# Self attention of a decoder layer: the third query/key transpose moved ahead of the third value product, and the sum behind that product moved behind the second pair of masked maxima

## The chip, the cores and the metric

The kernel runs on one core of a Trainium2 chip. It is one program for one decoder layer. The metric is device time in microseconds (us) of one launch. A core has five engines that run their own instruction streams and meet at semaphores: TensorE (PE: matmuls and transposes), VectorE (DVE), ScalarE (ACT), GpSimd (POOL) and SyncE (SP), which here only issues transfers.

## The reference, cut to what matters

The layer is self attention, cross attention and a layer of experts, each followed by a residual and a layer norm. The change is in self attention alone: 16 batch rows, 256 positions, width 512, 16 heads of 32.

```python
xn = (x - mu) * rsqrt(var + LN_EPS) * ln_gamma + ln_beta
q, k, v = heads(xn @ Wq + bq), heads(xn @ Wk + bk), heads(xn @ Wv + bv)
q, k = apply_rope(q), apply_rope(k)
scores = einsum('bhid,bhjd->bhij', q, k) / sqrt(D_HEAD)
scores = scores * mask + (1.0 - mask) * -1e9          # causal
out = einsum('bhij,bhjd->bhid', softmax(scores), v)
out = out.transpose(0, 2, 1, 3).reshape(B, L, D_MODEL) @ Wo + bo
x = _layernorm(x + (x + out))
```

## The kernel before, in words

Every product is made in three matmuls of float32r halves (high by high, high by low, low by high), so each tile that a product reads is first copied as its high half by ScalarE and then has its low half made by VectorE, as a subtraction.

Self attention is a software pipeline over the batch rows: `body(b)` holds the attention of row b, the end of row b-1 (steps whose names begin with p) and the beginning of row b+1 (steps whose names begin with n). Rows 1 to 14 run in a hardware loop, the others are written out. The order of the steps is written out by hand for each engine, in the lists `PE1`, `DVE1`, `ACT1` and `POOL1` (lines 91 to 106). The steps:

- `("S", g)`: scores of the four heads of group g (L677). VectorE takes the masked maxima in two pairs of heads (L564, parts 0 and 2), ScalarE the exponentials head by head (L478, parts 0 to 3).
- `("T", g, u)`: four 128x128 transposes of probabilities (L685), high half by ScalarE (L484), low half by VectorE (L574). TensorE waits for the exponentials of head u+1 (L682).
- `("V", g)`: the value product of group g (L655). ScalarE copies part of it (L513), VectorE adds the rest to that copy (L583); this sum is what the title means by the sum behind the value product. `("R", g)`: the transposed reciprocal sums (L719), with which VectorE scales (L589). `("ohi", g)`: the high half of the result by ScalarE (L523), the low half by GpSimd (L452).
- `("nproj", i)`: the query (i even) or key (i odd) projection of one half of the next row (L645), bias by VectorE (L607), rotation by GpSimd (L420, L423, L427). `("nturn", i)`: its four transposes (L707), high half by ScalarE (L498), low half by VectorE (L619).
- `("nval", 0)`, `("val", 1)`: the value projections (L645, bias L613). `("nz", j)`: transposes of the normed input (L693, L488, L601). `("py", t)`: the output projection (L645, L625).

Scores have four PSUM banks of their own. All other steps of TensorE share a ring of four banks (`RBANKS = 4`). A step takes the next bank in the order of `PE1`, and may start only when VectorE has finished with the step four places ahead of it; each VectorE step that frees a bank increments `r_dve`, so VectorE must free banks in the order in which TensorE takes them:

```python
if kind in RING1:
    ps = R_ps[ring.bank(step)]
    pe.wait_ge(s["r_dve"], ring.use(step))
```

In the stretch that the change touches, TensorE takes banks in the order nturn 0, nturn 1, V 2, R 2, nturn 2, nturn 3, nval 0, then the three T of group 3; so nval 0 needs the bank of V 2, and the first T of group 3 that of R 2. The next row goes on with `val 1`, `nz 0`, `nz 1`, `pV 3`, `pR 3` and `nproj 0`; the last of these waits for the low halves of both nz steps as well:

```python
if step == ("nproj", 0):
    pe.wait_ge(s["r_dve"], ring.freed(("nz", 1)))
```

The last row (b = 15) has none of the steps that begin with n. Behind it come the finishing steps, and only then does cross attention start.

Of the kernel before, what the change touches and what calls it, by code (L numbers as in the profile page):

```python
# [82 lines left out]
def turns_of(g):  # L83
    return [("T", g, u) for u in range(UNITS1)]


def parts_of(g, *js):
    return [("S", g, j) for j in js]
# [2 lines left out]
PE1 = ([("S", 0), ("val", 1), ("nz", 0), ("nz", 1), ("pV", 3), ("pR", 3), ("nproj", 0)] + turns_of(0)  # L91
       + [("S", 1), ("py", 0), ("py", 1), ("V", 0), ("R", 0), ("nproj", 1)] + turns_of(1)
       + [("S", 2), ("nproj", 2), ("V", 1), ("R", 1), ("nproj", 3)] + turns_of(2)
       + [("S", 3), ("nturn", 0), ("nturn", 1), ("V", 2), ("R", 2), ("nturn", 2), ("nturn", 3), ("nval", 0)] + turns_of(3))
DVE1 = (parts_of(0, 0, 2) + [("val", 1), ("nz", 0), ("nz", 1), ("pV", 3), ("pR", 3), ("nproj", 0), ("nstat", 2)] + turns_of(0) + [("rec", 0)]
        + parts_of(1, 0, 2) + [("py", 0), ("py", 1), ("pstat",), ("V", 0), ("R", 0), ("nproj", 1)] + turns_of(1) + [("rec", 1)]
        + parts_of(2, 0, 2) + [("nproj", 2), ("pnorm",), ("V", 1), ("R", 1), ("nproj", 3)] + turns_of(2) + [("rec", 2)]
        + parts_of(3, 0) + [("nturn", 0), ("nturn", 1), ("V", 2), ("R", 2)] + parts_of(3, 2) + [("nturn", 2), ("nturn", 3), ("nval", 0)]
        + turns_of(3) + [("rec", 3)])
ACT1 = (parts_of(0, 0, 1) + [("nz", 0), ("nz", 1)] + parts_of(0, 2) + [("pV", 3)] + parts_of(0, 3) + [("split", 0), ("pohi", 3), ("split", 1)] + turns_of(0)  # L100
        + [("spread", 0), ("nnorm", 2)] + parts_of(1, 0, 1, 2) + [("V", 0)] + parts_of(1, 3) + [("ohi", 0)] + turns_of(1)
        + [("spread", 1)] + parts_of(2, 0, 1, 2) + [("V", 1)] + parts_of(2, 3) + [("ohi", 1)] + turns_of(2)
        + [("spread", 2), ("nturn", 0), ("nturn", 1)] + parts_of(3, 0) + [("V", 2)] + parts_of(3, 1) + [("nturn", 2), ("nturn", 3)] + parts_of(3, 2)
        + [("ohi", 2)] + parts_of(3, 3) + turns_of(3) + [("spread", 3)])
POOL1 = [("base",), ("pohi", 3), ("split", 0), ("split", 1), ("nstat", 2), ("nproj", 0), ("pstat",), ("ohi", 0), ("nproj", 1), ("nproj", 2),
         ("nproj", 3), ("ohi", 1), ("ohi", 2)]

# [1711 lines left out]
```

## Time and profile before

| | |
|---|---|
| median of 3 runs | 3461.49 us (3460.51 to 3465.61) |
| the profiled execution's own time | 3466.59 us |
| its span in the profile | 3464.8 us |
| TensorE busy | 3319.6 us, 96% of the span |
| VectorE / ScalarE / GpSimd busy | 1802.8 / 1756.4 / 1247.4 us |
| mean granted TensorE clock | 0.979 of full speed |

The span is the time from the first to the last profiled instruction, and the execution's own time is 1.8 us longer. In a timeline row the two leading numbers are the start and the length in us; "x8" says that eight instructions are merged into the row; a bracket at the end gives how long the engine stood idle ahead of it and what released it. Matmuls overlap one another, so that the next one starts before the end of the one ahead of it.

### The profile page before, as it was taken

To read this page: it belongs to the slowest core of one execution; us is meant where nothing else is said; L and a number is where in the kernel's file an instruction comes from. 1 tells how busy PE (TensorE), PEld (TensorE's weight loads), DVE (VectorE), ACT (ScalarE), POOL (GpSimd) and SP (SyncE) were. 2 spreads that over 40 slices of the span, in tenths; PEclk is the share of its full clock that TensorE was granted. 3 is DMA by queue.
4 is the path that set the end of the run, shared out by engine and by line. 5 is a ranking of instruction groups with operands and counts; after the bars stand their busy time and mean duration, and the time that the engine had idled before them with its cause. 6 is when DMAs were issued, how large, how long until landed. Compare 5 with 4: busy or idle time off the path is not lost. (4 is left out here: it accounts for less than half of the span.)

```text
span 3464.8 us, 71201 instructions
## 1 busy us (share of the span) xinstructions
PE 3319.6 (96%) x23223; PEld 2965.4 (86%) x23223; DVE 1802.8 (52%) x4504; ACT 1756.4 (51%) x4492; POOL 1247.4 (36%) x1745
## 2 busy tenths in 40 slices
PE   5999999988999999999999599999999999999997
PEld 4888888877899998999889589899998889898987
DVE  4788888866666665666666432422233442424332
ACT  2777777766666665666666332422233442424331
POOL 3666666643444444444444201211111122122121
PEclk8999999989999999999999799999999999999999
DMA  2011111121100110101100321411122441414320
GB/s 87 25 36 36 36 36 36 36 110 62 44 30 36 42 42 30 36 30 42 42 30 25 110 72 49 151 54 52 54 96 97 145 151 54 145 54 151 121 78 38
DMA packets 97811, 225.87 MB, mean 65 GB/s; under 512 B 7776, under 2 KB 8032, under 8 KB 97760
## 3 DMA queue, kind: packets, MB, share of 16 engines
q1 hardware_dynamic: 83936, 174.89, 14.4%
q0 software_dynamic: 13824, 50.34, 4.1%
q8 instruction: 27, 0.44, 0.1%
q14 instruction: 24, 0.20, 0.0%
HBM read 165.40 MB, written 59.80 MB: 65 GB/s over the span
## 5 line engine op out<-in xcount | busy, mean ns | idle before, releaser
L1595 ACT ACTIVATE e_hf<-e_H,e_b1cur 128x256 f32<-128x256 f32 x512 | 214.6, 471 | 907.0 <-PE e_H L50 906.4
L48 PE MATMUL e_H<-e_xh,e_w1h 128*128 128x256 f32 x2048 | 583.0, 285 | 26.0 <-DVE e_xl L1683 13.0
L1658 DVE TENSOR_TENSOR e_hl<-e_hf,e_hh 128x512 fp32r<-128x512 f32 x256 | 165.8, 689 | 835.3 <-ACT e_hh L1601 835.3
L50 PE MATMUL e_H<-e_xh,e_w1l 128*128 128x256 f32 x2048 | 582.7, 285 | 0.0
L49 PE MATMUL e_H<-e_xl,e_w1h 128*128 128x256 f32 x2048 | 582.6, 284 | 0.0
L48 PEld LDWEIGHTS e_H<-e_xh,e_w1h 128*128 128x128 f32 x2048 | 396.0, 193 | 33.9 <-issue 15.9
L48 PE MATMUL e_Y<-e_w2h,e_hh 128*128 128x512 f32 x1024 | 401.0, 392 | 3.6 <-DVE e_hl L1658 3.1
L49 PE MATMUL e_Y<-e_w2l,e_hh 128*128 128x512 f32 x1024 | 400.5, 391 | 0.0
L49 PEld LDWEIGHTS e_H<-e_xl,e_w1h 128*128 128x128 f32 x2048 | 396.0, 193 | 4.6
L50 PE MATMUL e_Y<-e_w2h,e_hl 128*128 128x512 f32 x1024 | 398.8, 389 | 0.0
L50 PEld LDWEIGHTS e_H<-e_xh,e_w1l 128*128 128x128 f32 x2048 | 395.8, 193 | 0.0
L1054 ACT ACTIVATE c_probs<-c_probs,c_negmax 128x256 f32<-128x256 f32 x512 | 254.2, 498 | 111.9 <-DVE c_negmax L1108 111.9
L48 PE MATMUL c_R<-c_inTh,c_wh 128*128 128x256 f32 x1024 | 300.2, 293 | 2.1 <-DVE c_inTl L1131 2.0
L50 PE MATMUL c_R<-c_inTh,c_wl 128*128 128x256 f32 x1024 | 290.1, 283 | 0.0
L49 PE MATMUL c_R<-c_inTl,c_wh 128*128 128x256 f32 x1024 | 290.0, 283 | 0.0
L1004 POOL TENSOR_TENSOR c_rsum<-c_sums,c_minus 128x2 f32<-128x2 f32 x256 | 184.3, 720 | 258.2 <-ACT c_probs L1054 258.2
L1007 POOL TENSOR_SCALAR c_probs<-c_probs,c_rsum 128x256 f32<-128x256 f32 x512 | 240.3, 482 | 52.7 <-POOL c_rsum L1004 52.7
L1556 POOL DMA_DIRECT2D x<-e_acc x32 | 23.6, 737 | 649.4 <-DVE e_mv L1703 649.4
L478 ACT ACTIVATE a_probs<-a_probs,a_negmax 128x128 f32<-128x128 f32 (+1 forms) x512 | 227.1, 445 | 9.4 <-DVE a_negmax L564 4.7
L48 PEld LDWEIGHTS e_Y<-e_w2h,e_hh 128*128 128x128 f32 x1024 | 193.1, 189 | 40.9 <-DVE e_hl L1658 3.3
L50 PEld LDWEIGHTS e_Y<-e_w2h,e_hl 128*128 128x128 f32 x1024 | 192.7, 188 | 41.0
L49 PEld LDWEIGHTS e_Y<-e_w2l,e_hh 128*128 128x128 f32 x1024 | 193.2, 189 | 35.2
(213 smaller groups left out, 8449.7 us busy)
## 6 DMA issues: line engine op xcount, KB each, us to landing
e_raw<-in_L_ffn_W_dram SPq DMA_DIRECT2D x64, 1024.0 KB, 7.2
e_xraw<-x2T SPq DMA_DIRECT2D x32, 512.0 KB, 3.2
e_acc<-x POOLq DMA_DIRECT2D x32, 512.0 KB, 4.1
x<-e_acc POOLq DMA_DIRECT2D x32, 512.0 KB, 3.2
out_dram<-e_res POOLq DMA_DIRECT2D x32, 512.0 KB, 3.2
a_xs<-in_x_dram SPq DMA_DIRECT2D x17, 512.0 KB, 3.5
x<-c_acc SPq DMA_DIRECT2D x17, 512.0 KB, 2.8
x2T<-c_outT SPq DMA_DIRECT2D x17, 512.0 KB, 2.9
```

Of the source, the lines that this page charges most:

```text
L48: pe.matmul(out, sh, mh, start=first, stop=False)
L49: pe.matmul(out, sh, ml, start=False, stop=False)
L50: return pe.matmul(out, sl, mh, start=False, stop=last)
L478: last = act.activation(probs[:, j, S_COL[t]], probs[:, j, S_COL[t]], ACT.Exp, scale=-1.0, bias=negmax[:, t, j:j + 1], accum_out=sums[:, g ...
L1004: pool.tensor_tensor(rsum[:, j, :], sums[:, j, :], minus[:, :], ALU.pow).then_inc(s["own_pool"], 1)
L1007: last = pool.tensor_scalar(probs[j][:, t, :], probs[j][:, t, :], rsum[:, j, t:t + 1], 1.0, ALU.mult, ALU.mult)
L1054: last = act.activation(probs[j][:, t, :], probs[j][:, t, :], ACT.Exp, scale=-1.0, bias=negmax[:, j, t:t + 1], accum_out=sums[:, j, t:t + 1])
L1556: pool.dma_start(x2[b + 1].rearrange("(t p) d -> p t d", p=P), acc[:, :, :]).then_inc(s["acc_done"], 16)
L1595: last = act.activation(hf[j][:, a, :], H_ps[2 * (c % 2) + j][:, a * L:(a + 1) * L], ACT.Gelu, bias=b1cur[:, FT * c + 2 * j + a:FT * c + 2 ...
L1658: dve.tensor_tensor(hl[c % 2][:, 2 * j:2 * j + 2, :], hf[j][:, :, :], fp(hh[c % 2][:, 2 * j:2 * j + 2, :]), ALU.subtract).then_inc(s["h_lo ...
```

## The change

It reorders steps in three of the four hand-written lists, and adds or removes none. TensorE: nturn 2 now stands ahead of V 2 and R 2. VectorE: nturn 2 and the maxima of the second pair of heads of group 3 stand ahead of the sum of V 2 and the scaling of R 2. ScalarE: nturn 2 stands ahead of the exponentials of head 0, and the high half of group 2's result (ohi 2) behind those of head 3 instead of head 2. GpSimd's list stays. The banks follow from the new order: TensorE takes nturn 0, nturn 1, nturn 2, V 2, R 2, nturn 3, nval 0, and the T of group 3. So R 2 needs the bank of nturn 0, nturn 3 that of nturn 1, nval 0 that of nturn 2, and the first T of group 3 that of V 2.

```diff
 PE1 = ([("S", 0), ("val", 1), ("nz", 0), ("nz", 1), ("pV", 3), ("pR", 3), ("nproj", 0)] + turns_of(0)
        + [("S", 1), ("py", 0), ("py", 1), ("V", 0), ("R", 0), ("nproj", 1)] + turns_of(1)
        + [("S", 2), ("nproj", 2), ("V", 1), ("R", 1), ("nproj", 3)] + turns_of(2)
-       + [("S", 3), ("nturn", 0), ("nturn", 1), ("V", 2), ("R", 2), ("nturn", 2), ("nturn", 3), ("nval", 0)] + turns_of(3))
+       + [("S", 3), ("nturn", 0), ("nturn", 1), ("nturn", 2), ("V", 2), ("R", 2), ("nturn", 3), ("nval", 0)] + turns_of(3))
 DVE1 = (parts_of(0, 0, 2) + [("val", 1), ("nz", 0), ("nz", 1), ("pV", 3), ("pR", 3), ("nproj", 0), ("nstat", 2)] + turns_of(0) + [("rec", 0)]
         + parts_of(1, 0, 2) + [("py", 0), ("py", 1), ("pstat",), ("V", 0), ("R", 0), ("nproj", 1)] + turns_of(1) + [("rec", 1)]
         + parts_of(2, 0, 2) + [("nproj", 2), ("pnorm",), ("V", 1), ("R", 1), ("nproj", 3)] + turns_of(2) + [("rec", 2)]
-        + parts_of(3, 0) + [("nturn", 0), ("nturn", 1), ("V", 2), ("R", 2)] + parts_of(3, 2) + [("nturn", 2), ("nturn", 3), ("nval", 0)]
+        + parts_of(3, 0) + [("nturn", 0), ("nturn", 1), ("nturn", 2)] + parts_of(3, 2) + [("V", 2), ("R", 2), ("nturn", 3), ("nval", 0)]
         + turns_of(3) + [("rec", 3)])
 ACT1 = (parts_of(0, 0, 1) + [("nz", 0), ("nz", 1)] + parts_of(0, 2) + [("pV", 3)] + parts_of(0, 3) + [("split", 0), ("pohi", 3), ("split", 1)] + turns_of(0)
         + [("spread", 0), ("nnorm", 2)] + parts_of(1, 0, 1, 2) + [("V", 0)] + parts_of(1, 3) + [("ohi", 0)] + turns_of(1)
         + [("spread", 1)] + parts_of(2, 0, 1, 2) + [("V", 1)] + parts_of(2, 3) + [("ohi", 1)] + turns_of(2)
-        + [("spread", 2), ("nturn", 0), ("nturn", 1)] + parts_of(3, 0) + [("V", 2)] + parts_of(3, 1) + [("nturn", 2), ("nturn", 3)] + parts_of(3, 2)
-        + [("ohi", 2)] + parts_of(3, 3) + turns_of(3) + [("spread", 3)])
+        + [("spread", 2), ("nturn", 0), ("nturn", 1), ("nturn", 2)] + parts_of(3, 0) + [("V", 2)] + parts_of(3, 1) + [("nturn", 3)] + parts_of(3, 2, 3)
+        + [("ohi", 2)] + turns_of(3) + [("spread", 3)])
```

## Rows read from the trace of the kernel before

**Rows 1.** The page of the profile: the span, and busy time by engine.
```profile
span 3464.8 us, 71201 instructions
PE 3319.6 (96%) x23223; PEld 2965.4 (86%) x23223; DVE 1802.8 (52%) x4504; ACT 1756.4 (51%) x4492; POOL 1247.4 (36%) x1745
```
**Rows 2.** Windows: length, busy us by engine, then granted clock, DMA share, GB/s.
```profile
128.80:698.80 570.00, 558.23 (x4370) 480.20 (x4369) 462.15 (x1508) 427.09 (x1327) 357.13 (x404) 1.00 0.10 36
750.00:780.00 30.00, 21.53 (x99) 17.25 (x99) 10.97 (x35) 13.19 (x43) 4.49 (x4) 0.50 0.11 37
787.00:800.00 13.00, 6.55 (x29) 6.21 (x30) 7.09 (x12) 5.62 (x10) 1.95 (x8) 0.50 0.67 229
```
**Rows 3.** TensorE's waits, 85 to 745 us: us in total, times, longest.
```profile
PE a_R L645 <- DVE a_o L583: 13.5, 15, 0.9
```
**Rows 4.** Timeline of TensorE over the touched stretch of one row.
```profile
409.59 1.09 PE L707 MATMUL a_R<-ident,a_turned 128*128 128x128 f32 x8
410.51 0.39 PE L655 MATMUL a_R<-a_pTh,a_v 128*128 128x256 f32 x1
...
412.29 0.28 PE L655 MATMUL a_R<-a_pTl,a_v 128*128 128x128 f32 x1
...
412.64 1.04 PE L707 MATMUL a_R<-ident,a_turned 128*128 128x128 f32 x8
414.59 0.50 PE L645 MATMUL a_R<-a_wh,a_zh 128*128 128x512 f32 x1 [0.91 <-DVE a_o L583]
...
417.50 1.47 PE L685 MATMUL a_R<-ident,a_probs 128*128 128x128 f32 x12
...
425.53 0.47 PE L645 MATMUL a_R<-a_wh,a_zh 128*128 128x512 f32 x1
```
**Rows 5.** Timeline of VectorE over the same stretch.
```profile
411.54 1.28 DVE L619 TENSOR_TENSOR a_qkl<-a_R,a_qkh 128x512 fp32r<-128x512 f32 x2
413.68 0.86 DVE L583 TENSOR_TENSOR a_o<-a_R,a_low_o 64x256 f32<-64x256 f32 x2 [0.85 <-ACT a_low_o L513]
414.57 0.42 DVE L589 TENSOR_TENSOR a_o<-a_o,a_R 128x256 f32<-128x256 f32 x1
...
416.02 1.28 DVE L619 TENSOR_TENSOR a_qkl<-a_R,a_qkh 128x512 fp32r<-128x512 f32 x2
...
418.76 1.89 DVE L574 TENSOR_TENSOR a_pTl<-a_R,a_pTh 128x512 fp32r<-128x512 f32 x3 [0.28 <-ACT a_pTh L484]
...
423.96 1.29 DVE L601 TENSOR_TENSOR a_zl<-a_R,a_zh 128x512 fp32r<-128x512 f32 x2 [0.28 <-ACT a_zh L488]
```
**Rows 6.** Timeline of ScalarE over the same stretch.
```profile
412.87 0.77 ACT L513 ACTIVATE a_low_o<-a_R 64x256 f32<-64x256 f32 x2
...
416.47 0.40 ACT L523 ACTIVATE a_oTh<-a_o 128x256 fp32r<-128x256 f32 x1
416.78 0.39 ACT L478 ACTIVATE a_probs<-a_probs,a_negmax 128x128 f32<-128x128 f32 x1
...
418.13 1.58 ACT L484 ACTIVATE a_pTh<-a_R 128x512 fp32r<-128x512 f32 x3 [0.38 <-PE a_R L685]
...
423.32 1.08 ACT L488 ACTIVATE a_zh<-a_R 128x512 fp32r<-128x512 f32 x2 [0.16 <-PE a_R L693]
```
**Rows 7.** Timeline of GpSimd: the ends of the rotations for nturn 2 and 3.
```profile
406.96 1.28 POOL L427 TENSOR_TENSOR a_turned<-a_turned,a_turn_sin 128x512 f32<-128x512 f32 x1
...
411.43 1.29 POOL L427 TENSOR_TENSOR a_turned<-a_turned,a_turn_sin 128x512 f32<-128x512 f32 x1
```
**Rows 8.** Timeline of TensorE in the last row (b = 15).
```profile
763.91 2.27 PE L685 MATMUL a_R<-ident,a_probs 128*128 128x128 f32 x8 [0.89 <-ACT a_probs L478]
...
774.94 0.77 PE L645 MATMUL a_R<-a_wh,a_oTh 128*128 128x512 f32 x1 [3.17 <-POOL a_oTl L452]
```
**Rows 9.** Timeline of ScalarE in the last row.
```profile
762.78 0.40 ACT L478 ACTIVATE a_probs<-a_probs,a_negmax 128x128 f32<-128x128 f32 x1 [0.99 <-DVE a_negmax L564]
...
766.22 0.60 ACT L484 ACTIVATE a_pTh<-a_R 128x512 fp32r<-128x512 f32 x1 [0.31 <-PE a_R L685]
```

## The prediction

> **What bounds the kernel now.** I read the page first. TensorE is busy 96% of the span, the next engine 52% [rows 1]. So a change off TensorE's path is worth nothing unless TensorE waits for it, and the question is where TensorE stands still. The windows place self attention: the loop's passes for rows 1 to 13 fill the 570.00 us from 128.80 to 698.80 (43.85 each) at granted clock 1.00, with 558.23 us busy, which leaves 11.8 us idle, 0.91 in each pass [rows 2]. The waits name nearly all of it: 15 waits of the value projection (nval 0, L645) for the sum of V 2 (L583), 13.5 us together, 0.9 each [rows 3]. That is the wait which the change addresses, one in each of rows 0 to 14.
>
> The timelines of one pass show how it arises [rows 4 to 6]. V 2 ends on TensorE at 412.29 + 0.28 = 412.57. ScalarE copies part of it from 412.87, VectorE adds the rest from 413.68 to 414.54, and nval 0 starts at 414.59, so a release costs 0.05 us. Without the wait nval 0 would start as soon as the eight transposes from 412.64 let it: the same eight from 409.59 were followed by V 2 at 410.51, 0.92 us later, so at 413.56. The wait costs 414.59 - 413.56 = 1.03 us of pace per row (the profile's 0.91 counts from the modelled end of the last transpose), at most 15 x 1.03 = 15.5 us.
>
> **The change part by part.**
>
> *The wait removed.* nval 0 now needs the bank of nturn 2 instead of V 2's. VectorE's subtractions for nturn 0 and 1 start at 411.54 [rows 5]; three subtractions of this size in a row take 1.89 us (L574, x3), so nturn 2's is done at 413.43, seen at 413.48, against 413.56: a slack of 0.08 us. ScalarE's copy is there in time: three copies of that size take 1.58 [rows 6], so nturn 2's copy costs 0.53 and moves V 2's copy from 412.87 to 413.40; the nturn 2 copy itself stands ahead of head 0's exponentials, which take 0.97 (as head 3's, from 416.78 to the beginning of the idle at 418.13 - 0.38 = 417.75), and ends by 412.43. Gain 1.03.
>
> *The waits that are new on TensorE.* Four transposes are 0.46 us. nturn 2 starts near 410.51, and its rotation ended on GpSimd at 408.24 [rows 7]. V 2 and R 2 come 0.46 later, and R 2 needs nturn 0's bank, free at about 412.2, against 412.86. nturn 3 keeps its place at 412.64 + 0.46 = 413.10; it needs nturn 1's bank (412.82 + 0.05) and its rotation (412.72): slack 0.23. None costs anything as long as these hold. V 2 itself had waited for nothing, and gains cover from the four transposes ahead of it.
>
> *The sum behind the maxima.* Queued behind VectorE's moved maxima are V 2's sum, R 2, nturn 3 and nval 0. The four maxima take 416.02 - 414.91 = 1.11 [rows 5], so from 413.43 to 414.54. ScalarE's copy of V 2, 0.81 from 413.40, is there at 414.21. The sum runs to 415.40, R 2 to about 415.8. Who waits for it is the first T of group 3, which TensorE reaches at 417.50 - 1.03 = 416.47. Slack 1.0, so this move costs nothing.
>
> *ScalarE, the debt.* Its work from nturn 0's copy to head 3's exponentials or ohi 2 is the same in both orders, and its rows of before have no idle in it until 417.75; its first T copy came at 418.13 after 0.38 of idle [rows 6]. TensorE now offers the T transposes 1.03 earlier, so the copy is wanted at 417.10, and ScalarE is free at 417.75 at the latest: it is 0.65 us late. VectorE, which waited for that copy (0.28 idle [rows 5]), is as late, and so are the reciprocals, the next row's first maxima and exponentials. The first place with slack is the nz copy, 0.16 idle before [rows 6], which leaves 0.49. Then nproj 0 waits for nz's low halves: they ended at 423.96 + 1.29 = 425.25, seen at 425.30, and nproj 0 started at 425.53 [rows 4, 5], a slack of 0.23. So 0.26 comes back as a new wait of nproj 0 on VectorE, and the gain is 1.03 - 0.26 = 0.77. This counts ScalarE's idle from the ends of instructions; its instructions overlap (two copies took 1.08 [rows 6], one 0.5 to 0.6), so it could have gone on up to 0.1 us sooner, at both idle places. I take a debt smaller by about 0.08: 0.85 per row. Moving ohi 2 behind head 3 does not alter the sum of the work; it brings head 3's exponentials 0.31 earlier (416.78 - 416.47), to 417.45, for the third T, which TensorE reaches eight transposes behind the first, at 416.47 + 0.92 = 417.39. That may cost 0.1 there, but is no addition: it is paid out of the same 0.26. The bounds per row are 0.77 and 1.03.
>
> *The last row.* It has no nturn; only the order of maxima and exponentials counts. ScalarE stood idle 0.99 for the maxima of heads 2 and 3 [rows 9], which now are there. Heads 2 and 3 follow directly from 761.8 and end near 763.7, so the last four transposes, half of a row of eight that began at 763.91 [rows 8], take 1.1 and end at 764.8; the last copy starts there instead of at 766.22: 1.4 us. Everything behind it waits for its predecessor (the output projection at 774.94 after 3.17 idle [rows 8]), so 1.4 is handed on whole. Bounds 0.7 and 1.4.
>
> *Sum.* 15 x 0.85 + 1.4 = 12.8 + 1.4 = 14.2 us. Against the profiled execution's 3466.59 that gives 3452.4. That execution lies 5.1 above the median of the runs, so for the median I take 14.2 off 3461.49: 3447.3 us.
>
> *The clock.* The loop stood at 1.00 with one idle of 0.9 in every pass [rows 2, 3], so closing these gaps gives back no clock time. The Trainium skill, "TensorE: Matmul & The Clock Gate", section "A second HAM failure mode: psum-queue depth-cycling", says that short idles at each change of PSUM bank can make the clock swing between its two levels; by it, closing the waits would win clock time on top, and this case's loop does not show the swing. Behind the loop the clock is at half (1.2 GHz) in 750 to 780 and 787 to 800 [rows 2], with 21.53 and 6.55 us of TensorE's work. That work now comes 13 us sooner, and where the clock rises and falls against it may shift. If all of the later 6.55 ran at full clock it would save about 3.3; as much could be lost in the other stretch. I take 0, and 3 each way for the range.
>
> **The rivals.**
>
> 1. *The full gain.* The debt is hidden, because ScalarE's and VectorE's overlap is better than the idle counts say. It speaks for this that all the slack needed is 0.26 us; against, that ScalarE has no idle in the stretch. 15 x 1.03 + 1.4 = 16.9: 3444.6 us.
> 2. *A larger debt.* V 2's copy, head 1 and nturn 3's copy now stand in another order, and a hitch of 0.3 among them raises the debt from 0.65 to 0.95, leaving 1.03 - (0.95 - 0.16 - 0.23) = 0.47 per row: 15 x 0.47 + 1.4 = 8.4, 3453.0 us; at 0.4 the gain is 0.37, and 3454.5. For it: slacks of 0.08 and 0.23 on nval 0 and nturn 3. Against: a hitch of TensorE ahead of the T steps costs nothing extra, as ScalarE is the late one.
> 3. *Slower: the bank of V 2.* The first T of group 3 waits for the sum, which now stands behind three subtractions and four maxima. It decides from the point where the bank comes free later than 417.50, the start before; I have 415.40, so VectorE would have to be 2.1 later. If it came at 418.5, each row would lose 1.0: 15 - 1.4 = 13.6 more, 3475 us. Nothing in the rows makes it so late.
> 4. *The clock by activity.* The same page, section "What's actually happening", says that the default is the slow clock and that activity releases it. As a mechanism here: work moved 13 us forward meets the end stretch's slow clock differently, and the result leaves the forecast by more than 3 us either way, 3442 or 3452.
>
> **How the numbers follow.** Forecast (0.77 to 0.95 per row) 0.55; rival 1 0.20; rival 2 0.15; rival 3 0.05; rival 4 0.05. 0.2% is 6.9 us, about what a measurement of this kernel can tell from no change. Faster by more: the forecast, rivals 1 and 4, and a small part of rival 2: 0.82. Within: most of rival 2: 0.13. Slower: 0.05. The predicted time is the forecast's, 3447.3. The range goes from rival 1 with the clock's 3 in favour, 3441.6, to the lower gain of 0.77 (13.0 with the last row) with 3 against and some spread of the runs, 3455, which takes in most of rival 2.
>
> **What would show it.** In the profile after: the waits of L645 for L583 are gone (15 before); a pass takes 0.8 to 0.9 less than 43.85; ScalarE's T copies of group 3 start without idle; nproj 0 waits 0.1 to 0.3 for L601; the third T of group 3 waits 0.1 or less for L478; the last row's ScalarE has no 0.99 idle. Wrong would be: waits of L645 for L619 in nval 0, of L685 for L583, a gap at nturn 3 for L427, or a pass shortened by less than 0.6.

## The result, and the profile after

The changed kernel takes 3452.7 us (median of 8 runs, 3450.0 to 3456.67) against 3463.41 us before (8 runs, 3460.51 to 3467.02): ratio 0.9968, 95% interval 0.9958 to 0.9979. It is faster by 10.7 us, 0.31%; the forecast was 14.2 us. Its profiled execution took 3455.28 us with a span of 3453.6, against 3466.59 and 3464.8 before, so the traces differ by 11.2 us and can account for the result.

The wait that the change was to remove is gone. Of TensorE's waits between 85 and 745 us, as the profile after lists them (total, times, longest), none is for V 2's sum in nval 0, which made 13.5 us in [rows 3]:

```profile
PE a_S L677 <- issue: 2.3, 13, 0.2
PE a_R L685 <- ACT a_probs L478: 2.1, 3, 0.8
PE a_R L655 <- DVE a_pTl L574: 1.7, 1, 1.7
PE a_R L685 <- DVE a_o L583: 0.7, 1, 0.7
PE a_R L645 <- POOL a_oTl L452: 0.2, 1, 0.2
```

The one wait for L583 that is left stands at 89.73, in group 1 of row 0, for the sum of V 0, which the change does not touch. The first line of the list is new, and so is one in the list of the queue of weight loads (PEld) in the loop, 128.8 to 688 us, after:

```profile
PEld a_S L677 <- issue: 11.5, 52, 0.4
...
PEld a_R L685 <- ACT a_probs L478: 3.2, 13, 0.3
```

A register instruction of TensorE's sequencer at L713, which each of the 14 passes (rows 1 to 14) makes once at the same place, ahead of pV 3, tells the length of a pass, before and after:

```profile
L713 PEldq FUSED_REGOPS  x14: 37/37/42, 128.8 to 698.8; - x14
```
```profile
L713 PEldq FUSED_REGOPS  x14: 37/37/42, 127.2 to 688.9; - x14
```

570.0 / 13 = 43.85 us before and 561.7 / 13 = 43.21 after: 0.64 us less per row, where 0.85 was forecast. The window over the same 13 passes has 559.24 us of TensorE's work in 561.70, so 2.5 us idle instead of 11.8 [rows 2]:

```profile
127.20:688.90 561.70, 559.24 (x4369) 479.89 (x4368) 460.63 (x1508) 424.31 (x1327) 357.06 (x404) 1.00 0.11 36
```

TensorE in the pass that answers to [rows 4], profile after:

```profile
404.10 1.53 PE L707 MATMUL a_R<-ident,a_turned 128*128 128x128 f32 x12
407.26 0.41 PE L719 MATMUL a_R<-ident,a_rec 128*128 128x128 f32 x2
407.50 0.62 PE L707 MATMUL a_R<-ident,a_turned 128*128 128x128 f32 x4
407.99 0.50 PE L645 MATMUL a_R<-a_wh,a_zh 128*128 128x512 f32 x1
...
410.89 1.70 PE L685 MATMUL a_R<-ident,a_probs 128*128 128x128 f32 x12
412.81 0.33 PE L677 MATMUL a_S<-a_qkh 32*128 32x128 f32 x4 [0.21 <-issue]
```

From the first nturn to nval 0 it is 407.99 - 404.10 = 3.89 us, where it was 414.59 - 409.59 = 5.00: 1.11 gained, with no idle. The loss is behind it. The rows of the weight loads show where, first before, then after:

```profile
417.26 1.47 PEld L685 LDWEIGHTS a_R<-ident,a_probs 128*128 128x128 f32 x12
418.90 0.19 PEld L677 LDWEIGHTS a_S<-a_qkh 32*128 32x128 f32 x4 [0.17 <-issue]
```
```profile
410.66 1.03 PEld L685 LDWEIGHTS a_R<-ident,a_probs 128*128 128x128 f32 x8
411.94 0.42 PEld L685 LDWEIGHTS a_R<-ident,a_probs 128*128 128x128 f32 x4 [0.25 <-ACT a_probs L478]
412.78 0.22 PEld L677 LDWEIGHTS a_S<-a_qkh 32*128 32x128 f32 x4 [0.42 <-issue]
```

From the first load of the T transposes to the next row's scores it was 1.64 us and is 2.12: 0.48 given back, and 1.11 - 0.48 = 0.63 is near the pass's gain. The pass shown is one of the two longest here: the same stretch takes 2.07 to 2.08 us in ten of the 13 passes, 2.10 in one and 2.12 in two, so that 0.45 is given back on average. Row 14, which leaves the loop, tells the two parts apart; the profile after:

```profile
713.12 1.03 PEld L685 LDWEIGHTS a_R<-ident,a_probs 128*128 128x128 f32 x8
714.40 0.42 PEld L685 LDWEIGHTS a_R<-ident,a_probs 128*128 128x128 f32 x4 [0.25 <-ACT a_probs L478]
714.99 0.19 PEld L677 LDWEIGHTS a_S<-a_qkh 32*128 32x128 f32 x4 [0.17 <-issue]
```

The wait of the third T is the same 0.25, but only 714.99 - 713.12 = 1.87 passes: 0.23 more than before. The other 0.25 of the pass shown (0.21 in most passes) appears only where the loop turns.

What releases the third T are head 3's exponentials. ScalarE and VectorE after, to be read beside [rows 5, 6]:

```profile
411.69 0.19 ACT L478 ACTIVATION_READ_ACCUMULATOR a_probs<-a_probs,a_negmax 128x1 f32 x1
411.79 0.41 ACT L523 ACTIVATE a_oTh<-a_o 128x256 fp32r<-128x256 f32 x1
412.09 1.54 ACT L484 ACTIVATE a_pTh<-a_R 128x512 fp32r<-128x512 f32 x3
```
```profile
406.05 1.88 DVE L619 TENSOR_TENSOR a_qkl<-a_R,a_qkh 128x512 fp32r<-128x512 f32 x3
...
408.96 0.85 DVE L583 TENSOR_TENSOR a_o<-a_R,a_low_o 64x256 f32<-64x256 f32 x2
...
417.86 1.29 DVE L601 TENSOR_TENSOR a_zl<-a_R,a_zh 128x512 fp32r<-128x512 f32 x2 [0.28 <-ACT a_zh L488]
```

Head 3's exponentials end at 411.88, and the load follows at 411.94. ScalarE has no idle in the stretch, as before. V 2's bank was free at 409.81, 0.85 ahead of the first T's load at 410.66. nproj 0 started at 419.45 (next fence), 0.30 behind the end of nz's low halves (417.86 + 1.29 = 419.15), without waiting, and 6.64 us behind the scores at 412.81, against 6.63 before (425.53 - 418.90).

```profile
419.45 0.48 PE L645 MATMUL a_R<-a_wh,a_zh 128*128 128x512 f32 x1
```

The 11.2 us of the span, from the two traces: 0.9 in the beginning, ahead of anything that the change touches (the first nturn of row 0 starts at 102.66 before and 101.75 after), where TensorE's slow clock lay otherwise; 0.8 in row 0; 8.3 in 13 passes; 1.75 from row 14's start (698.8 and 688.9) to cross attention's first transposes (791.47 and 779.82); and 0.45 lost behind them. Order alone made 0.8 + 8.3 + 0.9 + 1.3 = 11.3, with row 14's 0.9 (1.11 less 0.23) and the last row's 1.3 shown below. The clock of the beginning in one window (columns as in [rows 2]), before, then after:

```profile
84.00:87.40 3.40, 3.40 (x17) 3.40 (x18) 2.06 (x16) 3.40 (x11) 3.32 (x5) 0.50 0.03 7
```
```profile
84.00:87.40 3.40, 3.40 (x24) 3.08 (x23) 1.67 (x13) 3.40 (x12) 3.32 (x4) 1.00 0.01 2
```

### The profile page after: what moved, and what is told of

The parts are those of the page before. It is cut to its first block and busy times, and to the rows that moved or that the text cites. A ratio compares the mean times of both kernels' runs of the same rounds, so it can differ in the third digit from the quotient of the medians.

```text
span 3453.6 us, 71229 instructions
## 1 busy us (share of the span) xinstructions
PE 3317.5 (96%) x23223; PEld 2963.4 (86%) x23223; DVE 1800.8 (52%) x4504; ACT 1752.6 (51%) x4492; POOL 1250.8 (36%) x1745
## 5 line engine op out<-in xcount | busy, mean ns | idle before, releaser
L48 PEld LDWEIGHTS e_H<-e_xh,e_w1h 128*128 128x128 f32 x2048 | 395.9, 193 | 34.1 <-issue 15.9
```

What stands on the lines that cost most here:

```text
L48: pe.matmul(out, sh, mh, start=first, stop=False)
```

## The experiments

All were timed in 5 rounds beside the kernel before, whose median was 3463.35 in each of the two groups (27 and 17 runs). "Changed" is the changed kernel. Passes are read from the same instruction as above. The 95% intervals of the ratios are 6 to 10 us wide and overlap from one variant to the next, so differences between variants of the changed kernel are read from the lengths of the passes, not from the medians.

**One step of ScalarE back.** Changed, with:

```diff
-... parts_of(3, 1) + [("nturn", 3)] + parts_of(3, 2, 3)
-        + [("ohi", 2)] + turns_of(3) + [("spread", 3)])
+... parts_of(3, 1) + [("nturn", 3)] + parts_of(3, 2)
+        + [("ohi", 2)] + parts_of(3, 3) + turns_of(3) + [("spread", 3)])
```

> The changed kernel, with ohi 2 back ahead of head 3's exponentials on ScalarE, where it stood before the change. ScalarE does the same work in sum, but head 3's exponentials end 0.31 us later. Theory A (what limits the changed kernel is the third T of group 3, which waits for head 3's exponentials): a pass grows from 43.21 by 0.31 to 43.5 us, and the gain over the kernel before falls from 10.7 to about 6 us. Rival B (the debt of the prediction: ScalarE's sum of work reaches nproj 0 through the nz steps): nothing moves, 43.21 and 10.7 us.

3456.93 us (11 runs), ratio 0.998 (0.9971 to 0.9989): 6.4 us gained instead of 10.7. A pass is (695.5 - 129.7) / 13 = 43.52 us, 0.31 more. The weight loads of this kernel:

```profile
415.09 1.03 PEld L685 LDWEIGHTS a_R<-ident,a_probs 128*128 128x128 f32 x8
416.68 0.42 PEld L685 LDWEIGHTS a_R<-ident,a_probs 128*128 128x128 f32 x4 [0.57 <-ACT a_probs L478]
417.47 0.22 PEld L677 LDWEIGHTS a_S<-a_qkh 32*128 32x128 f32 x4 [0.38 <-issue]
```

The wait grew from 0.25 to 0.57. So 0.31 of ScalarE's work ahead of head 3's exponentials is 0.31 of a pass: theory A holds to the hundredth, and rival B, the prediction's own account of the debt, falls, since ScalarE's sum of work was the same. That ohi 2 moved behind head 3 was a part of the change worth 13 x 0.31 = 4 us.

**A copy moved from ScalarE to VectorE.** Changed, with nturn 3's high half made by VectorE (lines behind it shift by up to five):

```diff
                     elif kind == "nturn":          # ScalarE
                         i = step[1]
+                        if i == 3:
+                            continue
...
                         w, t = i % 2, i // 2       # VectorE
-                        dve.wait_ge(s["qk_hi"], 4 * (b + 1) + i + 1)
                         q = slice(t * P, (t + 1) * P)
+                        if i == 3:
+                            dve.wait_ge(s["r_ready"], ring.use(step))
+                            dve.tensor_copy(qkh[w][:, :, q], ps[:, :].rearrange("p (g q) -> p g q", g=QUADS)).then_inc(s["qk_hi"], 1)
+                        dve.wait_ge(s["qk_hi"], 4 * (b + 1) + i + 1)
```

> The changed kernel, with the high half of nturn 3 copied by VectorE instead of ScalarE, which takes 0.47 us out of ScalarE's work ahead of head 3's exponentials and puts about 0.6 us on VectorE, which had 0.32 and 0.83 us idle in that stretch. Theory A: the wait of the third T goes away or nearly so, a pass falls from 43.21 to 42.75 to 42.85 us, and the gain over the kernel before is 16 to 18 us. Rival C (VectorE now releases the T banks and the copies' successors too late): a pass stays at 43.1 or more, with a wait of TensorE for VectorE's L619 or L574. Rival B: the debt falls too, but only by what it was in the trace, which shows no wait of nproj 0, so no gain at all.

3447.74 us (5 runs, 3445.0 to 3456.2), ratio 0.9959 (0.9946 to 0.9973): 15.6 us gained. A pass is (686.1 - 127.1) / 13 = 43.00, 0.21 less than changed, not the 0.36 to 0.46 expected. The wait for the exponentials is gone, as theory A says. What is left, in this kernel's weight loads:

```profile
409.30 1.48 PEld L690 LDWEIGHTS a_R<-ident,a_probs 128*128 128x128 f32 x12
411.18 0.22 PEld L682 LDWEIGHTS a_S<-a_qkh 32*128 32x128 f32 x4 [0.40 <-issue]
```

1.88 us to the scores, 0.24 more than before the change, with only 0.01 in the transposes' own row and 0.40 of "issue" ahead of the scores. VectorE's subtraction for nturn 3, whose bank the third T needs, ended at 409.55 + 0.69 = 410.24:

```profile
408.83 0.68 DVE L622 CAST a_qkh<-a_R 128x512 fp32r<-128x512 f32 x1
409.55 0.69 DVE L624 TENSOR_TENSOR a_qkl<-a_R,a_qkh 128x512 fp32r<-128x512 f32 x1
```

That is close to the time at which the third T's load is due (8 loads in 1.03 from 409.30), so rival C is right in a small part: the late bank keeps the third T waiting hardly at all, but the scores behind it come late. This raised theory D, that what comes late is the loop's turn on TensorE's sequencer; it is tested below, and the last experiment settles it for this kernel.

**Without the maxima.** Changed, with the maxima of heads 2 and 3 back behind R 2. The expectation calls this the transpose alone; ScalarE's new order, ohi 2 included, is in it too:

```diff
-... [("nturn", 0), ("nturn", 1), ("nturn", 2)] + parts_of(3, 2) + [("V", 2), ("R", 2), ("nturn", 3), ("nval", 0)]
+... [("nturn", 0), ("nturn", 1), ("nturn", 2), ("V", 2), ("R", 2)] + parts_of(3, 2) + [("nturn", 3), ("nval", 0)]
```

> The changed kernel, with the maxima of heads 2 and 3 back behind R 2 on VectorE: the transpose is moved alone. Theory A: VectorE idles until ScalarE has copied V 2, so the maxima end about 1.9 us later than in the changed kernel, the exponentials of heads 2 and 3 start about 0.4 late, and the third T waits 0.4 longer: a pass of 43.6 us, a gain of 3 to 5 us over the kernel before. Rival B: the exponentials' lateness is not seen at the third T but adds to the debt at nproj 0, with a wait there. If the maxima's place is worth nothing: 43.21 and 10.7 us.

3459.49 us (11 runs), ratio 0.999 (0.9981 to 1.0): 3.9 us. A pass is (696.6 - 127.6) / 13 = 43.77, more than the 43.6 expected, because the second T waits as well. Weight loads:

```profile
414.46 0.59 PEld L685 LDWEIGHTS a_R<-ident,a_probs 128*128 128x128 f32 x4
415.41 0.42 PEld L685 LDWEIGHTS a_R<-ident,a_probs 128*128 128x128 f32 x4 [0.36 <-ACT a_probs L478]
416.29 0.42 PEld L685 LDWEIGHTS a_R<-ident,a_probs 128*128 128x128 f32 x4 [0.46 <-ACT a_probs L478]
417.08 0.22 PEld L677 LDWEIGHTS a_S<-a_qkh 32*128 32x128 f32 x4 [0.37 <-issue]
```

VectorE stood idle 0.74 for V 2's copy ahead of the sum, and the exponentials behind it came late. Without the maxima's move, the transpose brings nval 0 forward and gives nearly all of it back at the T steps: the 13 passes are worth 13 x 0.08 = 1.0 of the 3.9 us. The last row's gain is missing too: ScalarE is idle 0.99 for the maxima there again, as in [rows 9].

**The maxima alone.** The kernel before, with:

```diff
-        + parts_of(3, 0) + [("nturn", 0), ("nturn", 1), ("V", 2), ("R", 2)] + parts_of(3, 2) + [("nturn", 2), ...
+        + parts_of(3, 0) + [("nturn", 0), ("nturn", 1)] + parts_of(3, 2) + [("V", 2), ("R", 2)] + [("nturn", 2), ...
```

> The kernel before, with only the maxima of heads 2 and 3 moved ahead of V 2's sum. The sum starts when the maxima are done, 0.25 us later than before (413.93 against 413.68 in the trace of before), and nval 0 still waits for it: a pass of 44.10 instead of 43.85, 15 times 0.25 = 3.8 us lost, less about 1.3 gained in the last row: 2.4 us slower than the kernel before. If VectorE's idle of 0.85 ahead of the sum hid it all: 1.3 us faster.

3463.11 us (11 runs), ratio 1.0001 (0.9992 to 1.001): no change that can be told. A pass is (702.5 - 130.3) / 13 = 44.02, 0.17 longer (0.25 expected), 2.5 us in 15 rows, of which the last row's 1.3 should come back; 1.2 slower lies within the interval. This kernel's waits of TensorE show the price at its place, 15.9 us instead of the 13.5 of [rows 3]:

```profile
PE a_R L645 <- DVE a_o L583: 15.9, 15, 1.1
```

So neither part is worth much without the other (3.9 us for the transpose with ScalarE's new order, and no change that can be told for the maxima), and all together give 10.7.

**The last row alone.** The kernel before, in which `body(B - 1, ...)` of VectorE and ScalarE uses the changed lists.

> The kernel before, with the new orders of VectorE and ScalarE in the last row (b = 15) alone; TensorE's order is the same there in both. By the prediction's sum for the last row the last copy of the T transposes of group 3 comes 1.4 us sooner, in the trace of the changed kernel 1.3 us were gained up to the last ohi. Expected: 1.3 us in the trace between the copy of V 2 and ohi 3 of the last row, and 3462 us in time, 0.3 to 2.5 us faster than before, which the clock's placing behind it can blur. If the last row is worth nothing: the same interval as before, 13.57 us.

3461.47 us (11 runs), ratio 0.9996 (0.9987 to 1.0005): as expected not to be told from no change by time. In the last row's ScalarE timeline it is 772.61 - 760.33 = 12.28 us from V 2's copy to ohi 3, against 773.58 - 760.01 = 13.57 before: 1.29 gained (1.4 in the prediction). In the changed kernel it is 761.54 - 749.26 = 12.28 as well. This kernel, where L527, L498 and L537 are V 2's copy, the T copies and ohi:

```profile
760.33 0.77 ACT L527 ACTIVATE a_low_o<-a_R 64x256 f32<-64x256 f32 x2 [2.19 <-PE a_R L669]
...
764.07 1.66 ACT L498 ACTIVATE a_pTh<-a_R 128x512 fp32r<-128x512 f32 x3
...
772.61 0.42 ACT L537 ACTIVATE a_oTh<-a_o 128x256 fp32r<-128x256 f32 x1 [1.45 <-DVE a_o L603]
```

**TensorE's loop unrolled by two.** Changed, with:

```diff
-            with pe.Fori(1, B - 1) as b:
+            with pe.Fori(1, B - 1, 2) as b:
                 body(b, PE1)
+                body(b + 1, PE1)
```

> The changed kernel, with TensorE's hardware loop over rows 1 to 14 unrolled by two. Theory D (part of the loss at the third T is the loop's turn on TensorE's sequencer, which cannot run ahead while the third T waits: 0.79 to 0.84 us from the third T's first weight load to the next row's scores in a loop pass, 0.587 in row 14, which leaves the loop): every second row shows 0.59 instead of 0.80, two rows take 86.2 instead of 86.42 us, and the kernel is 1.5 us faster than the changed one, 12.2 faster than before. Rival E (the 0.2 is the price of the wait itself or of two waits in a row, not of the turn): all rows stay at 0.79 to 0.84, 10.7 us.

In the trace theory D holds: two rows take (642.9 - 125.8) / 6 = 86.18 us (86.42 changed, 86.2 expected). A row ahead of the turn, then one inside the body:

```profile
537.68 1.03 PEld L685 LDWEIGHTS a_R<-ident,a_probs 128*128 128x128 f32 x8
538.97 0.42 PEld L685 LDWEIGHTS a_R<-ident,a_probs 128*128 128x128 f32 x4 [0.26 <-ACT a_probs L478]
539.81 0.22 PEld L677 LDWEIGHTS a_S<-a_qkh 32*128 32x128 f32 x4 [0.42 <-issue]
...
580.93 1.03 PEld L685 LDWEIGHTS a_R<-ident,a_probs 128*128 128x128 f32 x8
582.21 0.42 PEld L685 LDWEIGHTS a_R<-ident,a_probs 128*128 128x128 f32 x4 [0.25 <-ACT a_probs L478]
582.80 0.19 PEld L677 LDWEIGHTS a_S<-a_qkh 32*128 32x128 f32 x4 [0.17 <-issue]
```

With the same wait, 2.13 against 1.87 us from first load to scores. In time, the 1.5 us expected are not seen: 3452.71 us (7 runs), ratio 0.9971 (0.996 to 0.9982), as good as changed; the interval is wider than the effect.

**Both.** The copy on VectorE and the unrolled loop.

> The changed kernel, with the high half of nturn 3 copied by VectorE and TensorE's loop unrolled by two. Without the wait for the exponentials the third T's first weight load comes 1.055 us behind the first one's (0.995 before the change) and the loop's turn is 0.815 of which 0.59 would be there without it. Theory D: two rows take 86.00 less 0.23 = 85.8 us, and the kernel is 17 us faster than before, the fastest of all here. Rival E: 86.0 and 15.6.

3446.0 us (5 runs, 3443.8 to 3447.33), ratio 0.9951 (0.9937 to 0.9965): 17.4 us faster than before, and by its median 6.7 below the changed kernel, though the two ratios' intervals overlap (0.9958 is the lower end of changed). It has the lowest median of all that were run. Two rows take (642.3 - 127.8) / 6 = 85.75 us, 0.25 less than with the copy alone. A row ahead of the turn, then one inside the body:

```profile
537.81 1.47 PEld L690 LDWEIGHTS a_R<-ident,a_probs 128*128 128x128 f32 x12
539.68 0.22 PEld L682 LDWEIGHTS a_S<-a_qkh 32*128 32x128 f32 x4 [0.40 <-issue]
...
580.81 1.47 PEld L690 LDWEIGHTS a_R<-ident,a_probs 128*128 128x128 f32 x12
582.45 0.19 PEld L682 LDWEIGHTS a_S<-a_qkh 32*128 32x128 f32 x4 [0.17 <-issue]
```

Inside the body it is 1.64 us, as before the change: the late bank by itself costs 0.01 at most. The 0.23 that the copy on VectorE still lost against that, 1.87 where the loop turns, is all the turn's.

## Why the prediction was right, and where its size was off

- *Where TensorE stands still, and what removes it.* Right. The 15 waits for V 2's sum are gone, and 1.11 was gained at nval 0 (1.03 worked out). nturn 2's subtraction, expected with a slack of 0.08, ended at 406.05 + 1.88 = 407.93, was seen at about 407.98 with the 0.05 of a release, and nval 0 started at 407.99. TensorE's rows show no idle there, but the slack was all but used up.
- *The new waits at nturn 2, R 2 and nturn 3.* None appeared.
- *The sum behind the maxima.* Right in the loop: V 2's bank was free 0.85 ahead of the first T's load (1.0 expected ahead of its transposes). That this move "costs nothing" was too little said: left out, it takes 6.8 of the 10.7 us with it, since the exponentials then come too late (a pass of 43.77 instead of 43.21) and the last row's gain is gone.
- *ScalarE's debt.* The debt was real: the first T copy came at 412.09, and counted as the prediction did (0.63 behind the first T at 410.89) it was wanted at 411.52, so 0.57 late, which is what the prediction took (0.65 less 0.08). But the step that carried it on to nproj 0 failed. nproj 0 never waited; TensorE had already given back more than the debt's remainder at the third T.
- *The third T.* This is the mis-sized term. The prediction gave it 0.1 and "no addition". It is 0.48 in the pass shown and 0.45 on average: 0.23 for head 3's exponentials, and 0.21 to 0.26 for the loop's turn behind. The exponentials were not late against the account (411.88 measured; 417.45 less 5.49, the distance of the two passes' scores, is 411.96). What was wrong is when TensorE wants them. It was counted from the start of the third T's matmuls, and the load goes first: before the change the third T's first load starts at 418.26 and its first matmul at 418.37, 0.11 later. That matmul follows the group's first (417.50) by 0.87, where 0.92 was taken, and the 0.05 of a release was left out. With the 0.06 that the prediction's own times give (417.45 and 417.39) this makes 0.27, and the load came 0.28 late: it was due at 410.66 + 1.00 = 411.66, by its distance in the group before, and came at 411.94; 0.23 of that reached the scores. And the prediction looked only at what waits, not at what the sequencer has to do behind the waiting instruction.
- *Sum.* 15 x 0.85 was forecast for the rows; 0.8 + 8.3 + 0.9 = 10.0 came, and 1.3 in the last row instead of 1.4. The median moved 10.7 where 14.2 was forecast. The measured 0.64 per row lies outside the stated bounds of 0.77 and 1.03, and the gain is below the 13.0 of the lower bound. The range held it only through what was added for the clock and the spread of the runs, neither of which made the difference: order made 11.3. That part of being right is luck. The "larger debt" rival came nearer in size, with 0.47 per row and 8.4 us in all, by luck as well, since its mechanism, a hitch in ScalarE's queue, did not occur.
- *The clock.* The loop stood at 1.00 after as before. Behind the loop 0.4 was lost between the last row's ohi 3 and cross attention (773.58 to 791.47 before, 761.54 to 779.82 after); over the first 9.42 us of it the mean granted clock was 0.64 before and 0.60 after, so its placing shifted there. At the kernel's beginning it gave 0.9 in this pair of traces. Both are less than the 3 us allowed.

## What to carry to other kernels

When a wait of the bounding engine is removed, its next waits move up by the same amount; look for the engine that had no idle in the stretch (here ScalarE, 0.38 us of slack against 1.03 wanted), and go by the time at which the weight load, not the matmul, wants the data. An order of steps is worth what all its parts do together: here the transpose without the maxima gave 3.9 us of 10.7, and the maxima without the transpose nothing that can be told. A wait that is released late just ahead of the end of a hardware loop can cost more than itself: 0.25 of wait cost 0.44 to 0.49 in all, and a late bank that cost next to nothing inside the unrolled body cost 0.23 where the loop turned.

## What the runs showed of the hardware that was not expected

TensorE's loop turn was hidden here only while its sequencer ran ahead of the queue. The trace after the change has the loop's branch on the sequencer 14 times (shortest, median and longest in ns; the 76 is row 14's, which leaves the loop):

```profile
L724 PEldq COMPARE_BRANCH  x14: 76/208/237, 152.8 to 714.5; - x14
```

In the pass shown the third T's load was released at 411.94 and the scores' load came at 412.78, 0.84 us later (0.79 in most passes), where it took 0.59 in row 14, with the four transposes' own time in both. The kernel before had 12 transposes without a wait there, and showed 1.64 us with and without a turn. The kernels above agree (changed, unrolled, the copy on VectorE, and both), so it is shown that the turn is exposed by 0.21 to 0.26 us when something is released late just ahead of it.

The branch's records show that the sequencer itself is held by the wait. Before the change the branch stood at 417.90, 0.36 ahead of the third T's first load at 418.26. After it, the branch stands at 412.04, 0.10 behind that load, and with ohi 2 back at 416.78, again 0.10 behind (416.68), though the wait was 0.57 there instead of 0.25. The Trainium skill, "Runtime: NRT & Kernel Launch", section "Instruction fetch mechanics", says that a taken branch to code outside the fetched pages has to fetch it before it goes on; no run here tells how much of the 0.25 is fetching.
